# ScalarE copies the queries ahead of the first keys and values, and SyncE stores the runs of h ahead of loading the runs of the gated values

**Profile.** How to read it: one execution, slowest core, us unless ns; L and a number is a source line. 1 busy time by engine, 2 the same in 40 slices (tenths; PEclk the granted TensorE clock), 3 DMA queues, 4 the chain that set the end, 5 groups by cost and what they waited for, 6 DMA issues and landing times. The chain is left out here.

```text
span 1562.9 us, 33775 instructions
## 1 busy us (share of the span) xinstructions
PE 1456.8 (93%) x10394; PEld 1350.2 (86%) x10394; DVE 1043.5 (67%) x2632; ACT 887.4 (57%) x3239; POOL 109.4 (7%) x247
## 2 busy tenths in 40 slices
PE   8899999999999999999999999999999999885881
PEld 7789999999999999899999999999999998872780
DVE  6766666667666766666666676667666655275777
ACT  4456556666566656566656666655666665671330
POOL 2000000000000000000000000000000001000000
PEclk9999999999999999999999999999999999998996
DMA  9444444443443344444444344444442221268008
GB/s 214 113 104 100 103 105 107 107 102 97 100 102 99 100 102 102 107 107 102 102 104 102 98 101 103 99 102 104 107 107 72 72 70 39 69 214 342 25 2 329
DMA packets 239752, 173.42 MB, mean 111 GB/s; under 512 B 167160, under 2 KB 222168, under 8 KB 238680
## 3 DMA queue, kind: packets, MB, share of 16 engines
q1 hardware_dynamic: 239032, 172.11, 41.4%
q10 hardware_dynamic: 672, 0.69, 0.2%
HBM read 110.10 MB, written 62.62 MB: 111 GB/s over the span
## 5 line engine op out<-in xcount | busy, mean ns | idle before, releaser
L789 ACT ACTIVATE ffn<-ffn 128x196 f32<-128x196 f32 x1024 | 330.2, 323 | 131.0 <-PE ffn L654 130.7
L654 PE MATMUL ffn<-x_t_hi,pat_w_hi 128*128 128x392 f32 x1024 | 354.2, 346 | 2.2 <-DVE x_t_lo L964 1.4
L654 PE MATMUL ffn<-x_t_lo,pat_w_hi 128*128 128x392 f32 x1024 | 349.6, 341 | 0.0
L654 PE MATMUL ffn<-x_t_hi,pat_w_lo 128*128 128x392 f32 x1024 | 346.3, 338 | 0.0
L654 PEld LDWEIGHTS ffn<-x_t_hi,pat_w_hi 128*128 128x128 f32 x1024 | 192.4, 188 | 6.8 <-DVE x_t_lo L964 1.6
L789 ACT ACTIVATION_READ_ACCUMULATOR ffn<-ffn 128x1 f32 x1024 | 195.1, 190 | 0.0
L654 PEld LDWEIGHTS ffn<-x_t_lo,pat_w_hi 128*128 128x128 f32 x1024 | 193.2, 189 | 1.3
L654 PEld LDWEIGHTS ffn<-x_t_hi,pat_w_lo 128*128 128x128 f32 x1024 | 192.7, 188 | 0.0
L581 PE MATMUL gen<-qkvu_w_hi,h_t_hi 128*98 128x512 f32 (+1 forms) x512 | 175.1, 342 | 18.8 <-ACT q_t L738 18.5
L748 ACT ACTIVATE shared<-gen 98x256 f32<-98x256 f32 x128 | 49.3, 386 | 223.9 <-POOL rstd_sq_half L1067 185.1
L581 PE MATMUL gen<-qkvu_w_hi,h_t_lo 128*98 128x512 f32 (+1 forms) x512 | 172.4, 337 | 0.0
(11 more groups left out here) (227 smaller groups left out, 2736.8 us busy)
## 6 DMA issues: line engine op xcount, KB each, us to landing
raw<-in_x_dram SPq DMA_DIRECT2D x752, 56.0 KB, 2.2
h_dram<-h SPq DMA_DIRECT2D x128, 98.0 KB
h_dram<-h_runs SPq DMA_DIRECT2D x124, 98.0 KB
h<-h_dram SPq DMA_DIRECT2D x31, 392.0 KB
x_dram<-shared SPq DMA_DIRECT2D x31, 392.0 KB
pat_nat<-x_dram SPq DMA_DIRECT2D x124, 98.0 KB
g_dram<-shared SPq DMA_DIRECT2D x30, 392.0 KB
pat_nat<-g_dram SPq DMA_DIRECT2D x120, 98.0 KB
```

The costliest lines, as they stand in the source:

```text
L654: last = pe.matmul(fb[f % FFN_BANKS][:, 0:T2], a[:, d, f * P:(f + 1) * P], b[:, d, :], start=n == 0, stop=n == 3 * s.halves - 1)
L789: last = act.activation(cols, cols, ACT.Gelu, accum_out=gelu_sum[:, par, at:at + 1])
```

**Starting point.**

| what | value |
|---|---|
| median of 3 runs | 1561.69 us (1559.82 to 1564.03) |
| the profiled execution: time, span | 1564.65 us, 1562.9 us |
| mean granted TensorE clock | 0.982 |
| PE, PEld busy | 93%, 86% |
| DVE, ACT, POOL busy | 67%, 57%, 7% |
| DMA | 173.42 MB, mean 111 GB/s |

**Task.**

```python
h = patches @ W.T + b + pos                              # 64 x 196 x 256
x = layernorm(h)
q = relu(x @ Wq.T) / 4;  k = relu(x @ Wk.T) / 4          # 16 heads of 16
v = x @ Wv.T;            u = silu(x @ Wu.T)
out = q @ (k.T @ v)                                      # per head
h = h + (rms_norm(out) * u) @ Wo.T
x2 = layernorm(h)
acts = gelu(x2 @ input_patterns.T).mean(tokens)          # 64 x 2048
# top-k of acts, two small layers with top-k, one row per image:
h = h + row[:, None, :]
```

**Patch.** Two edits. SyncE issues the four stores of the next pair's `h_runs` ahead of the four loads of this pair's gated runs; each keeps its own wait. ScalarE leaves out the k and v copies of kvu0 and kvu1 at their places and makes them right behind the two q copies.

```diff
@@ serve_pair (SyncE)
                     if not is_first:
                         store_work(p, j, g_made, g_dram, g_stored)
+                    store_runs_of_h(p + 1, (j + 1) % 2)
                     if not is_first:
                         load_runs(p, j, g_stored, g_dram, g_in)
-                    store_runs_of_h(p + 1, (j + 1) % 2)
                     load_h(p + 1, (j + 1) % 2)
@@ q_relu, k_and_v_or_tanh (ScalarE)
                     act.activation(q_t[:, m], gb[m][:, 0:T2], ACT.Relu, scale=s.head ** -0.5).then_inc(q_made, 1)
-
-            def k_and_v_or_tanh(i, j, n):
+                for n in range(2):
+                    k_and_v_or_tanh(i, j, n, behind_q=True)
+
+            def k_and_v_or_tanh(i, j, n, behind_q=False):
                 p = 2 * i + j
                 img, part = divmod(n, 3)
+                if n < 2 and not behind_q:
+                    return
```

**Outcome.** Run time stayed within half a per cent, up by 0.48%.

| | before | after |
|---|---|---|
| median of 7 runs each | 1561.69 us (1559.82 to 1564.03) | 1569.94 us (1566.72 to 1572.55) |
| ratio, 95% interval | | 1.0048 (1.0033 to 1.0062) |
| span of the profiled execution | 1562.9 us | 1565.0 us |
| mean granted TensorE clock | 0.982 | 0.982 |

The changed kernel is slower by half a per cent. The wait that the prediction wanted gone is gone, and another stands in its place. These are the page's costliest groups of the kernel after (group | busy, mean ns | idle before, releaser); they answer to the earlier trace rows.

What follows compares the result with a forecast made beforehand. The prediction took TensorE to bound this part, with its wait for the q copies as the only repeated one inside the pairs. It summed 1561.7 - 22 + 16 to about 1556 us, range 1542 to 1573 us.

Steps and rivals of the forecast that it cites:

- The wait that the prediction wanted gone: TensorE's wait at kvu2 for the first q copy: 18.5 us in all, about 0.6 us in each of 31 pairs.
- The gain: With q copies first on ScalarE, kvu2's 18.5 us wait goes, plus restart cost beyond modelled idle: an estimated 22 us.
- The place of the price: On SyncE the gated loads start 1.25 us later behind the h stores, so a new wait appears ahead of Wo.
- the slack of 0.74 us: Between the split's end at 594.84 us and the start of the product with Wo at 595.58 us, before the change.
- The size of the price: Ahead of Wo: loads 1.25 us later, slack 0.74 us, so some 0.5 us a pair, about 16 us over 30 pairs.
- The other side: Gated loads queue behind h-store packets, land 2 us late; Wo waits 1.3 us a pair, 39 in all: 1578 us.
- the earlier h: Storing h earlier brings GpSimd's deviation forward, but with q first TensorE no longer waits for it; no size given.

**Why the prediction was wrong.**

The main cause of the measured outcome: SyncE's new order puts all four stores of h in front of the gated loads, and the gated runs land so late that TensorE waits for them ahead of the product with Wo. The stage ahead of it grew from 12.82 to 13.71 us in each of some 30 pairs. With SyncE's order put back and ScalarE's edit kept the kernel took 1540.83 us; with both edits it took 1569.94. On top of ScalarE's edit the order costs 29 us (28 by the two ratios to the kernel before), and ScalarE's edit had won 20.

The prediction was 1556 us, from a gain of 22 us and a price of 16.

- **The gain.** It said that the q copies wait behind a k copy that needs GpSimd's deviation, and that with q first TensorE's wait for them, 18.5 us, goes with what the restart costs: 22 us. Right. ScalarE's edit alone measured 1540.83 us against 1560.84, so 20.0 us. The stage ahead of kvu2 fell from 1.80 to 1.07 us. In the two traces the stretch from the first product with Wo to the last shrank by 24 us, so the medians leave some 4 us of it unaccounted for. The 18.5 us stood in 25 places, not in each of 31 pairs.
- **The place of the price.** It said that the gated loads would be issued later, and that a new wait would appear ahead of Wo once the slack of 0.74 us is spent. Right: SyncE's edit alone, with ScalarE as before, showed 23.3 us of that wait in 30 places and took 1567.99 us.
- **The size of the price, the step that failed.** It took the landing to slip by as much as the issue, 1.25 us, and the transpose, the split and the product to move with it. That left 0.5 us a pair beyond the slack, priced at 16 us. (Its own rows, transposes that end at 586.45 us and 2.04 us of issue, put the loads at 588.49 and not near 588.6, so 1.13 us later.) The loads were issued 1.15 us later, and VectorE took up the gated runs 1.92 us later (8.24 against 6.32 us behind the start of the transposes of h). ScalarE was by then idle and shortened the split by 0.37 us, from 3.18 to 2.81; the slack from the end of the split to the start of the product with Wo gave 0.69 (0.75 before, 0.06 left). What remains, 1.92 - 0.37 - 0.69 = 0.86 us, is the delay of Wo. It is not 0.5. The stage of Wo itself also grew by 0.12 us, from 2.84 to 2.96. Against the kernel with ScalarE's edit alone the whole pair is 0.91 us longer (40.94 against 40.03), 28 us in 31 pairs. The two traces agree: from the first product with Wo to the last they differ by 27.9 us. Their spans differ by only 22.8, as the trace of both edits was 1.5 us shorter ahead of that stretch and 3.6 us shorter behind it.
- **Why the landing slipped by more than the issue.** With two of the four stores ahead of the loads, and ScalarE's edit, the issue of the loads began as with ScalarE's edit alone (2.10 against 2.08 us behind the transposes), the load of h went out only after the landing, and the gated runs still came 0.46 us later (6.86 against 6.40). So stores that were only just issued hold up the loads behind them, beside the time they take on SyncE. The records of the DMA packets show it. The four stores and the four loads move 1568 packets of 256 bytes each; counted in order of start, in means over 30 pairs, the first packet of the loads starts 3.03 us behind the transposes before and 4.70 us with all four stores ahead, though SyncE began to issue the loads at 3.2. The packets of the stores, which start at 2.02, run ahead of them. The rows show in another way that issue is not transfer: with both edits, in one pair, SyncE was done with the four loads at 591.24 us and VectorE could begin at 594.40. The Trainium skill's page "Perfetto Trace Analysis", section "DMA Instruction — HWDGE (DVE, Sync)", says that the profiled window of such an instruction leaves out the data movement; the trace agrees, with those 3.16 us. "DMA: Bandwidth & Descriptors", also a page of the Trainium skill, section "Two DMAs through the same engine are not ordered", says that within one queue of one DMA engine descriptors start in order; the 0.46 us with the issue begun no later agree with loads that start behind the stores.
- **What stays open.** From three stores ahead to four the issue slipped by 0.62 us and the landing by 0.95. The packets place the other 0.33 us: the first packet of the loads slipped by 0.67 us (4.03 to 4.70), about as much as the issue, and the time from it to the taking up of the gated runs grew from 3.27 to 3.59, after 3.33 before and 3.31 with two ahead. With three ahead the load of h is issued after the gated runs have landed; with four it follows on their heels, 2.75 us before they are taken up, and some 270 of its 392 packets of 1024 bytes start before that. This points to the load of h and not to the packets of the fourth store, but no run held that load back with four stores ahead, so it is not shown.
- **The other side.** It named, as the strongest way to a slower kernel, loads that also queue behind the packets of the stores and land 2 us late, with 1.3 us a pair and 1578 us. The mechanism and the 2 us were nearly exact (1.92). The delay of Wo came out smaller, 0.86 us, for the 0.37 us that ScalarE gave back. The prediction gave 0.24 to a kernel slower by over 0.3%, which was too little: the rows gave no reason for a landing that follows the issue alone.
- **What it missed beside.** It saw that the earlier h would not be needed once q goes first. It didn't say the reverse: the stores of h put ahead, with ScalarE untouched, also end the wait for q (1.4 us left of 18.5). So ScalarE's edit had nothing left to win beside SyncE's: 1567.99 us without it and 1569.94 with it.

**What to carry to other kernels.**

When one engine issues all transfers in one order, moving a group ahead of another delays the second by the issue time of the first and by the packets of it that are still under way. Price both, and compare the delay with the slack of the engine that sets the end: here four stores ahead cost 29 us (1569.94 against 1540.83), and three cost nothing that can be measured (1541.20). Where two edits of one change remove the same wait, take the one that has no price.

**What the runs showed that was not expected.**

The price isn't linear. With ScalarE's edit, two or three stores ahead of the gated loads gave 1538.59 and 1541.20 us, within 3 us of the kernel with none ahead (1540.83). The fourth brought 1569.94: its landing crosses the slack in every pair, not in a few, since the start of the product with Wo behind the transposes has a standard deviation of only 0.15 us over 25 pairs.

TensorE's restart is seen in the rows. In one pair the first matmul after the new wait took 0.36 us by its record and the next began 0.20 us behind it, where the later ones begin 0.12 apart. Of the 0.12 us by which the stage of Wo grew, 0.08 can be this.
